# Two-layer graph network and expert block: edge counts and weight products laid out anew in the first stage

## The chip, the cores and the metric

One core of one Trainium2 chip runs the whole program. The metric is the device time of one execution in microseconds (us).

## What is computed

The input `x` has 1250 rows of 768 numbers, and a graph on these rows has 40,000 edges `src -> dst`, sorted by `dst`. A normalised copy of `x` goes through two layers of graph attention; the result is added to `x`; then a block with three attention experts and a projection follows. The change touches only the first stage, which prepares the first layer:

```python
h = layernorm(x)                              # 1250 x 768, padded to 1280 = 10 blocks of 128 rows
xl = h @ W1                                   # 768 x 1024, four heads of 256
alpha_src = einsum('nhc,hc->nh', xl, a_src1)  # the scores: one number per row and head
alpha_dst = einsum('nhc,hc->nh', xl, a_dst1)
skip = h @ Wr1 + br1                          # 768 x 1024
counts[s, d]                                  # how many edges go from s to d, 1280 x 1280
least[d, h] = min of -alpha_src[s, h] over all s with counts[s, d] > 0   # the masks; the softmax needs it
```

## The kernel before

The first stage is the function `prepare`. Five queues (sync, gpsimd, vector, scalar, tensor) run programs of their own, in an order written out by hand, and meet at semaphores. In the profile the engines are called SP, POOL, DVE, ACT and PE.

**Products.** There are ten blocks `b` of 128 rows. For each, PE transposes the normalised rows (`transposes`, L717), ACT copies the result as the high part (`move_xT`, L608), DVE takes the low part (`low_part`, L407), and PE multiplies with `W1` (`ps_w`, the first half of the block) and then with `Wr1` (`ps_s`, the second half): in each half two column parts of 18 matmuls, L741, because every product is made of three (high by high, high by low, low by high). The weights themselves have to be split first, in twelve tiles: `split_high` on ACT (L600) and `split_low` on DVE (L402); tiles 0 to 5 are `W1`, 6 to 11 are `Wr1`. In block 0, PE waits for each tile's low part. When the first half is done DVE takes the row scores (`scores`, L418), ACT moves the product out (`keep`, L627 and L628) and frees `ps_w` for the next block. When the second half is done ACT moves it out too (`take_skip`, L635).

**Counts.** The edges come in 79 groups of 512. A group needs key columns from DVE (`hot`, L435, four instructions), lane columns from ACT (`lanes`, L616 and L620) and one more from POOL (`first_lane`, L342), four matmuls on PE (L689), and an addition into the table on DVE (`add`, L446), which is done two groups later. Buffers hold three groups. In a product block PE has twelve places for a group: `between(n)` stands behind every six matmuls (2 k-tiles of one part).

**Order.** Groups 0 to 7 are counted ahead of all products (`FIRST = 8`); blocks 0 to 4 take twelve groups each, block 5 takes eleven. `COUNT_BLOCKS` is 6. Then a loop for edges that fit no window runs (`count_rest`, at the third place of block 6 on PE), and the table is ready. From it ACT makes a bfloat16 mask of 1280 columns for each source block `s` (`mark_absent`, L640, two buffers), and DVE folds it into the running minimum of four heads (`mask(s)`, L506 for `s` = 0, L509 for the other nine, four instructions each). Blocks 6 to 9 carry two masks each, between which DVE does `scores`, `statistics` and `low_part`; masks 8 and 9 come behind the last block. Then PE transposes the minima, DVE reduces them (L586), four small instructions (L590 to L593) end the stage, and the next stage begins behind a barrier.

Only the queue order ties `scores(b)` to `mask(first)`: on DVE it stands behind it. PE may start the first half of block `b + 1` when `low_part(b + 1)` and `keep(b)` are done, and its second half when `take_skip(b)` is done.

Of the kernel before, what the change touches and what calls it, by code (L numbers as in the profile page):

```python
# [15 lines left out]
P = 128  # L16
NB = 10
# [179 lines left out]
def prepare(nc, x, src, dst, dst_groups, counts, w, w_parts, w_raw, w_skip, skips, skips_raw, a_src, a_dst, b_skip, skip,  # L197
# [7 lines left out]
    F = HC  # L205
    PARTS = [0, BANK]

    FIRST, PER_BLOCK = 8, 12
    REST_GROUP = FIRST + PER_BLOCK + 4
    COUNT_BLOCKS = -(-(GROUPS - FIRST) // PER_BLOCK)  # L210
    OUTSTANDING = 3

    def groups_of(b):
        return range(min(GROUPS, FIRST + b * PER_BLOCK), min(GROUPS, FIRST + (b + 1) * PER_BLOCK))

    with ExitStack() as ctx:
        sb, ps, sem = scope(nc, ctx)
# [100 lines left out]
        def _(pool):  # L318
# [30 lines left out]
            normalize(0)  # L349
            pool.wait_ge(consts, 5)  # L350
            pool.wait_ge(lanes_ready, 1)
            for g in range(FIRST):
                first_lane(g)
                if g == 3:
                    normalize(1)

            pool.memset(xl_0[:, :, HID:HID + 1], 1.0)
            for u in (0, 1):
# [3 lines left out]
            pool.wait_ge(keys_ready, 1)  # L362
            pool.dma_start(bias_f[:, :], b_skip.rearrange("(p c) -> p c", p=P)).then_inc(bias_in, 16)
            pool.memset(three[:, :], 1.0).then_inc(three_set, 1)
            split = Chain(pool, bias_order)
            pool.wait_ge(bias_in, 16)
            for i in range(3):
# [5 lines left out]
            pool.dma_start(spread.rearrange("i p c -> p i c"), bias_parts[:, :, :]).then_inc(spread_out, 16)  # L373
            for b in range(NB):
                for i, g in enumerate(groups_of(b)):
                    first_lane(g)
                    if i == 2 and b == 0:
                        pool.wait_ge(spread_out, 16)
                        pool.dma_start(bias_rows[:, :], spread.rearrange("i p c -> i (p c)")).then_inc(rows_ready, 16)
                    if i == 8 and b + 2 < NB:  # L380
                        normalize(b + 2)
                if len(groups_of(b)) < 9 and b + 2 < NB:
                    normalize(b + 2)

        @block.vector
        def _(dve):
# [152 lines left out]
            dve.wait_ge(base_ready, 1)  # L539
            dve.wait_ge(looped, 1)  # L540
            splits = iter(range(len(tiles)))
            for g in range(FIRST):
                count(g)
                if g == 1:
                    low_part(0)
                if g == 2:
                    statistics(1)
                if g >= 2:
                    split_low(next(splits))
            MASKS = {6: (0, 2), 7: (2, 4), 8: (4, 6), 9: (6, 8)}  # L550
            for b in range(NB):
                for i, g in enumerate(groups_of(b)):
                    count(g)
                    if b == 0 and i < 6:
                        split_low(next(splits))
                    if i == 6:
                        scores(b, (0, 1))
                    if i == 7:
                        scores(b, (2, 3))
                    if i == 5 and b + 2 < NB:  # L560
                        statistics(b + 2)
                    if i == 9:
                        low_part(b + 1)
                    if b == 1 and i == 0:
                        find_rest()
# [6 lines left out]
                if b >= COUNT_BLOCKS:  # L572
                    first, end = MASKS[b]
                    mask(first)
                    scores(b, range(HEADS))
                    if b + 2 < NB:
                        statistics(b + 2)
                    if b + 1 < NB:
                        low_part(b + 1)
                    mask(first + 1)  # L580
            for s in range(MASKS[NB - 1][1], NB):
                mask(s)
            least, score = cols[:, 0, :, :], cols[:, 1, :, :]
# [13 lines left out]
        def _(act):  # L597
# [43 lines left out]
                               ).then_inc(absent_ready, 1)  # L641

            splits = iter(range(len(tiles)))
            split_high(next(splits))
            act.wait_ge(consts, 5)
            act.wait_ge(lanes_ready, 1)
            for g in range(FIRST):
                lanes(g)
                if g == 1:
                    move_xT(0)  # L650

                    act.wait_ge(keys_ready, 1)
                    for i, a in enumerate((a_src, a_dst)):
                        act.dma_start(att[:, i, :], a.rearrange("h c -> (h c)").partition_broadcast(P)).then_inc(att_in, 16)
                if g != 0:
                    split_high(next(splits))
            for b in range(NB):
                for i, g in enumerate(groups_of(b)):
                    lanes(g)
                    if b == 0 and i < 4:  # L660
                        split_high(next(splits))
                    if i == 1 and b:
                        take_skip(b - 1)
                    if i == 7:
                        keep(b)
                    if i == 8:
                        move_xT(b + 1)
# [2 lines left out]
                    mark_absent(0)  # L670
                    mark_absent(1)
                if b >= COUNT_BLOCKS:
                    at = 2 * (b - COUNT_BLOCKS) + 2
                    take_skip(b - 1)
                    mark_absent(at)
                    keep(b)
                    if b + 1 < NB:
                        move_xT(b + 1)
                    mark_absent(at + 1)
            take_skip(NB - 1)  # L680

        @block.tensor
        def _(pe):
# [64 lines left out]
                                n += 1  # L748

            transposes(0)  # L750
            for g in range(FIRST):
                count(g)
            for b in range(NB):
                todo = list(groups_of(b))

# [1814 lines left out]
```

## Time and profile before

| | us |
|---|---|
| median of three runs | 1255.0 |
| lowest and highest | 1251.88 and 1255.17 |
| the profiled execution | 1253.69 |
| its span | 1251.9 |

The span is what the trace covers, and 1.8 us lie around it. Busy shares of the span: PE 92%, DVE 69%, ACT 40%, POOL 15%. All times of the trace count from the start of the span; the stage under study ends at 297.3 us of it. A line of the timeline gives the start, the busy time, the engine, the source line, what is written and from what, and how many instructions were merged; in brackets stands the idle time ahead of it and what ended it. Instructions overlap a little at their ends, so the cost of one in a row of them is taken from start to start.

### The profile page before, as it was taken

Reading aid. Unit: us, or ns where it says so; the run is one execution under the profiler, and the core shown is the slowest. Engines: PE = TensorE matmul, PEld = TensorE weight load, DVE = VectorE, ACT = ScalarE, POOL = GpSimd, SP = SyncE. Lnnn points to the kernel's source line nnn. Section 1 sums busy time; section 2 is a strip of 40 time slices with the busy share of each in tenths; the row PEclk is TensorE's granted clock in tenths of the full one; section 3 lists DMA queues with packets and bytes.
Section 4 is the critical chain, followed back from the end, with each engine's and each line's share of the span. In section 5 each row is a group of like instructions: output and inputs, shape, how many; then the busy total and the mean of one; then the engine's idle time right before and its main releaser. Section 6 shows DMA issues by size and latency. Waiting matters only on the chain. (4 is left out here: it accounts for less than half of the span.)

```text
span 1251.9 us, 17603 instructions
## 1 busy us (share of the span) xinstructions
PE 1155.6 (92%) x6530; PEld 979.1 (78%) x6530; DVE 861.8 (69%) x1795; ACT 498.2 (40%) x911; POOL 185.9 (15%) x259
## 2 busy tenths in 40 slices
PE   2799999995999999999997999699999999999897
PEld 1466667763888888888885888589888988898797
DVE  7988887997899988676666699735543553355243
ACT  4778884231564464011133355423332242224110
POOL 4644442200000000000001132220120020003000
PEclk9799999997999999999997999989999999999899
DMA  7111111232641114212245122220020012003243
GB/s 246 44 64 47 59 66 47 88 149 90 214 136 59 51 46 139 80 64 79 82 135 205 34 76 77 73 92 1 17 98 5 5 47 68 1 14 106 63 156 123
DMA packets 52210, 101.58 MB, mean 81 GB/s; under 512 B 6472, under 2 KB 27052, under 8 KB 52126
## 3 DMA queue, kind: packets, MB, share of 16 engines
q1 hardware_dynamic: 47278, 95.37, 22.6%
q10 hardware_dynamic: 4608, 4.98, 1.1%
q8 instruction: 52, 0.85, 0.3%
q14 instruction: 32, 0.26, 0.1%
q0 software_dynamic: 240, 0.12, 0.1%
HBM read 70.88 MB, written 29.57 MB: 80 GB/s over the span
## 5 line engine op out<-in xcount | busy, mean ns | idle before, releaser
L1129 PE MATMUL banks_m<-xl,weight_m 128*128 128x257 f32 x800 | 177.1, 383 | 3.0 <-DVE weight_m L1008 3.0
L1129 PEld LDWEIGHTS banks_m<-xl,weight_m 128*128 128x128 f32 x800 | 152.2, 191 | 28.4 <-DVE weight_m L1008 6.6
L1728 PE MATMUL banks_x<-xl,part_high 128*128 128x512 f32 (+1 forms) x400 | 101.9, 347 | 4.9 <-DVE part_low L1533 4.9
L1049 ACT ACTIVATE weight_m<-weight_m,src_col 128x512 f32<-128x512 f32 (+1 forms) x120 | 77.0, 650 | 73.6 <-DVE weight_m L999 73.4
L741 PE MATMUL banks<-skips_high,xT 128*128 128x512 f32 x240 | 88.1, 416 | 0.0
L741 PE MATMUL banks<-weight_high,xT 128*128 128x512 f32 x240 | 87.4, 418 | 0.0
L1301 PE MATMUL banks_m<-skips_m,xT_m 128*128 128x512 f32 (+1 forms) x480 | 85.1, 336 | 0.0
L435 DVE TENSOR_SCALAR key_hot<-key_ids,key 128x360 bf16<-128x360 f16 x316 | 83.1, 324 | 0.3 <-DVE key L535 0.3
L1728 PEld LDWEIGHTS banks_x<-xl,part_high 128*128 128x128 f32 x400 | 70.6, 194 | 15.0 <-DVE part_low L1533 5.8
L1301 PEld LDWEIGHTS banks_m<-skips_m,xT_m 128*128 128x128 f32 x480 | 74.4, 190 | 9.4
L1301 PE MATMUL banks_m<-weight_high,xT_m 128*128 128x512 f32 (+1 forms) x320 | 81.0, 340 | 0.0
L689 PE MATMUL banks<-key_hot,lane_hot 128*128 128x360 bf16 x320 | 67.0, 336 | 13.9 <-DVE table L446 9.6
L616 ACT ACTIVATE distance<-lane_ids,minus_lane 128x128 bf16<-128x128 f16 x237 | 77.1, 389 | 4.4 <-PE banks L689 4.4
L999 DVE SCALAR_TENSOR_TENSOR weight_m<-level_m,src_col 128x512 f32<-128x512 f32 (+1 forms) x110 | 71.1, 647 | 8.3 <-PE banks_m L1129 7.6
L1987 PE MATMUL banks_x<-v,prob_T 128*128 128x256 f32 x495 | 67.6, 292 | 5.5 <-DVE prob_T L2197 4.6
L1008 DVE SCALAR_TENSOR_TENSOR weight_m<-weight_m,table 128x512 f32<-128x512 f32 (+1 forms) x120 | 71.2, 594 | 0.2 <-ACT weight_m L1049 0.2
L1987 PEld LDWEIGHTS banks_x<-v,prob_T 128*128 128x128 f32 x495 | 63.7, 199 | 8.6 <-DVE prob_T L2197 7.1
L1957 PE MATMUL banks_x<-w_v_high,tokens 128*128 128x256 f32 x360 | 69.2, 283 | 0.0
L1728 PE MATMUL banks_x<-xl,part_low 128*128 128x512 f32 x200 | 69.0, 345 | 0.0
L1970 PE MATMUL banks_x<-kT,qT 128*128 128x512 f32 (+3 forms) x324 | 66.8, 354 | 0.0
L342 POOL TENSOR_SCALAR lane_hot<-lane_ids,lane_f 128x128 bf16<-128x128 f16 x79 | 52.6, 669 | 84.8 <-PE banks L689 84.6
L689 PEld LDWEIGHTS banks<-key_hot,lane_hot 128*128 128x128 bf16 x320 | 26.4, 102 | 49.1 <-DVE table L446 24.1
(298 smaller groups left out, 2522.9 us busy)
## 6 DMA issues: line engine op xcount, KB each, us to landing
xl_rows<-xl_t SPq DMA_DIRECT2D x10, 514.0 KB, 3.5
xl<-xl_rows SPq DMA_DIRECT2D x4, 1285.0 KB, 7.6
skip<-out_p SPq DMA_DIRECT2D x10, 512.0 KB, 2.9
skip_t_m<-skip SPq DMA_DIRECT2D x10, 512.0 KB, 3.3
w_raw<-in_L_ffn_Wqk SPq DMA_DIRECT2D x6, 768.0 KB, 5.9
xt<-in_x SPq DMA_DIRECT2D x10, 384.0 KB, 3.9
out_m<-in_x SPq DMA_DIRECT2D x10, 384.0 KB, 3.0
skip<-out_m SPq DMA_DIRECT2D x10, 384.0 KB, 2.3
```

Of the source, the lines that this page charges most:

```text
L435: last = dve.tensor_scalar(key_hot[:, u, j, :], key_ids[:, :], key[:, g * GROUP + j:g * GROUP + j + 1], None, ALU.is_equal)
L616: last = act.activation(distance[:, u, j, :], lane_ids[:, :], ACT.Square, bias=minus_lane[:, g * GROUP + j:g * GROUP + j + 1])
L689: last = pe.matmul(of[:, 0:KEYS], lane_hot[:, u, j, :], key_hot[:, u, j, :], start=j == 0, stop=j == GROUP - 1)
L741: last = pe.matmul(to[:, at:at + BANK], left[:, k, :], right[:, k, at:at + BANK], start=(of is w_parts and k == 0 and i == 0), stop=(k == ...
L999: dve.scalar_tensor_tensor(out=weight[n % WEIGHTS][:, 0:wide], in0=level[r % 2][:, 0, 0:wide] if r else first_level[0], scalar=src_col[:, ...
L1008: dve.scalar_tensor_tensor(out=weight[n % WEIGHTS][:, 0:wide], in0=weight[n % WEIGHTS][:, 0:wide], scalar=1.0, in1=table[:, s, first * P:f ...
L1049: act.activation(weight[n % WEIGHTS][:, 0:wide], weight[n % WEIGHTS][:, 0:wide], ACT.Exp, bias=src_col[:, s, head, 1:2]).then_inc(exp_read ...
L1129: last = pe.matmul(sums[r % 2][:, k, 0:HID + 1], weight[n % WEIGHTS][:, k * P:(k + 1) * P], xl[:, head, s, :] if r else xl_0[:, s, :], sta ...
L1301: last = pe.matmul(to[:, n:n + wide], left[:, k, :], right[:, k, n:n + wide], start=(k == 0 and i == 0), stop=(k == HKT - 1 and i == 2))
L1728: last = pe.matmul(sums[r % 2][:, k, bank, 0:columns], of[:, k * P:(k + 1) * P], to[:, s, at:at + columns], start=(s == 0 and i == 0), sto ...
L1957: last = pe.matmul(ps_v[b % 2], left[:, k, b * P:(b + 1) * P], right[2][:, k, :], start=(k == 0 and j == 0), stop=(k == KT - 1 and j == 2))
L1987: last = pe.matmul(ps_y[:, 0:HD], left[:, s, :], right[:, s, :], start=(s == 0 and j == 0), stop=(s == i and j == 2))
```

## The change

`FIRST` now means the groups of block 0, which are nine; none is counted ahead of the products. Blocks 1 to 5 take twelve groups and block 6 takes the last ten, so `COUNT_BLOCKS` becomes 7, and `count_rest` moves on PE to the third place of block 7. The twelve splits of the weights are put between the first groups by the lists `HIGHS` (ACT, ahead of the lanes of each group) and `LOWS` (DVE, ahead of the keys of each group): two splits stand ahead of `low_part(0)`. On POOL the first three lane columns are drawn apart by the bias row's preparation and `normalize(1)`. Blocks 7 to 9 carry three masks each: one ahead of `scores(b)` and two behind `low_part(b + 1)`; mask 9 comes behind the last block.

```diff
--- before.py
+++ after.py
@@ -205,13 +205,16 @@
     F = HC
     PARTS = [0, BANK]
 
-    FIRST, PER_BLOCK = 8, 12
-    REST_GROUP = FIRST + PER_BLOCK + 4
-    COUNT_BLOCKS = -(-(GROUPS - FIRST) // PER_BLOCK)
+    FIRST, PER_BLOCK = 9, 12
+    REST_GROUP = FIRST + 5
+    COUNT_BLOCKS = 1 - (FIRST - GROUPS) // PER_BLOCK
+
+    HIGHS, LOWS = (3, 2, 2, 1, 1, 1, 1, 1, 0), (2, 2, 2, 1, 1, 1, 2, 1, 0)
     OUTSTANDING = 3
 
     def groups_of(b):
-        return range(min(GROUPS, FIRST + b * PER_BLOCK), min(GROUPS, FIRST + (b + 1) * PER_BLOCK))
+        end = FIRST + b * PER_BLOCK
+        return range(min(GROUPS, end - PER_BLOCK if b else 0), min(GROUPS, end))
 
     with ExitStack() as ctx:
         sb, ps, sem = scope(nc, ctx)
@@ -349,10 +352,8 @@
             normalize(0)
             pool.wait_ge(consts, 5)
             pool.wait_ge(lanes_ready, 1)
-            for g in range(FIRST):
-                first_lane(g)
-                if g == 3:
-                    normalize(1)
+            first_lane(0)
+            first_lane(1)
 
             pool.memset(xl_0[:, :, HID:HID + 1], 1.0)
             for u in (0, 1):
@@ -362,6 +363,8 @@
             pool.wait_ge(keys_ready, 1)
             pool.dma_start(bias_f[:, :], b_skip.rearrange("(p c) -> p c", p=P)).then_inc(bias_in, 16)
             pool.memset(three[:, :], 1.0).then_inc(three_set, 1)
+            first_lane(2)
+            normalize(1)
             split = Chain(pool, bias_order)
             pool.wait_ge(bias_in, 16)
             for i in range(3):
@@ -373,8 +376,9 @@
             pool.dma_start(spread.rearrange("i p c -> p i c"), bias_parts[:, :, :]).then_inc(spread_out, 16)
             for b in range(NB):
                 for i, g in enumerate(groups_of(b)):
-                    first_lane(g)
-                    if i == 2 and b == 0:
+                    if g > 2:
+                        first_lane(g)
+                    if i == 4 and b == 0:
                         pool.wait_ge(spread_out, 16)
                         pool.dma_start(bias_rows[:, :], spread.rearrange("i p c -> i (p c)")).then_inc(rows_ready, 16)
                     if i == 8 and b + 2 < NB:
@@ -539,27 +543,23 @@
             dve.wait_ge(base_ready, 1)
             dve.wait_ge(looped, 1)
             splits = iter(range(len(tiles)))
-            for g in range(FIRST):
-                count(g)
-                if g == 1:
-                    low_part(0)
-                if g == 2:
-                    statistics(1)
-                if g >= 2:
-                    split_low(next(splits))
-            MASKS = {6: (0, 2), 7: (2, 4), 8: (4, 6), 9: (6, 8)}
+            MASKS = {7: (0, 3), 8: (3, 6), 9: (6, 9)}
             for b in range(NB):
                 for i, g in enumerate(groups_of(b)):
+                    if b == 0:
+                        for _ in range(LOWS[i]):
+                            split_low(next(splits))
+                        if i == 0:
+                            low_part(0)
+                            statistics(1)
                     count(g)
-                    if b == 0 and i < 6:
-                        split_low(next(splits))
                     if i == 6:
                         scores(b, (0, 1))
                     if i == 7:
                         scores(b, (2, 3))
                     if i == 5 and b + 2 < NB:
                         statistics(b + 2)
-                    if i == 9:
+                    if i == (9 if b else FIRST - 1):
                         low_part(b + 1)
                     if b == 1 and i == 0:
                         find_rest()
@@ -577,7 +577,8 @@
                         statistics(b + 2)
                     if b + 1 < NB:
                         low_part(b + 1)
-                    mask(first + 1)
+                    for s in range(first + 1, end):
+                        mask(s)
             for s in range(MASKS[NB - 1][1], NB):
                 mask(s)
             least, score = cols[:, 0, :, :], cols[:, 1, :, :]
@@ -641,24 +642,22 @@
                                ).then_inc(absent_ready, 1)
 
             splits = iter(range(len(tiles)))
-            split_high(next(splits))
-            act.wait_ge(consts, 5)
-            act.wait_ge(lanes_ready, 1)
-            for g in range(FIRST):
-                lanes(g)
-                if g == 1:
-                    move_xT(0)
-
-                    act.wait_ge(keys_ready, 1)
-                    for i, a in enumerate((a_src, a_dst)):
-                        act.dma_start(att[:, i, :], a.rearrange("h c -> (h c)").partition_broadcast(P)).then_inc(att_in, 16)
-                if g != 0:
-                    split_high(next(splits))
             for b in range(NB):
                 for i, g in enumerate(groups_of(b)):
+                    if b == 0:
+                        for _ in range(HIGHS[i]):
+                            split_high(next(splits))
+                        if i == 0:
+                            act.wait_ge(consts, 5)
+                            act.wait_ge(lanes_ready, 1)
                     lanes(g)
-                    if b == 0 and i < 4:
-                        split_high(next(splits))
+                    if b == 0 and i == 0:
+                        move_xT(0)
+
+                        act.wait_ge(keys_ready, 1)
+                        for j, a in enumerate((a_src, a_dst)):
+                            act.dma_start(att[:, j, :], a.rearrange("h c -> (h c)").partition_broadcast(P)
+                                          ).then_inc(att_in, 16)
                     if i == 1 and b:
                         take_skip(b - 1)
                     if i == 7:
@@ -670,13 +669,14 @@
                     mark_absent(0)
                     mark_absent(1)
                 if b >= COUNT_BLOCKS:
-                    at = 2 * (b - COUNT_BLOCKS) + 2
                     take_skip(b - 1)
+                    at = 3 * (b - COUNT_BLOCKS) + 2
                     mark_absent(at)
                     keep(b)
                     if b + 1 < NB:
                         move_xT(b + 1)
-                    mark_absent(at + 1)
+                    for s in range(at + 1, min(NB, at + 3)):
+                        mark_absent(s)
             take_skip(NB - 1)
 
         @block.tensor
@@ -748,8 +748,6 @@
                                 n += 1
 
             transposes(0)
-            for g in range(FIRST):
-                count(g)
             for b in range(NB):
                 todo = list(groups_of(b))
```

## Rows read from the trace of the kernel before

**Rows 1.** Windows: length, busy us of PE PEld DVE ACT POOL, PEclk, DMA share, GB/s.

```profile
20.00:30.00 10.00, 4.97 (x20) 2.82 (x21) 8.80 (x24) 6.91 (x13) 6.18 (x8) 0.92 0.93 330
30.00:40.00 10.00, 5.22 (x16) 1.57 (x14) 10.00 (x22) 9.87 (x22) 8.21 (x13) 0.50 0.47 185
40.00:50.00 10.00, 9.07 (x36) 6.03 (x37) 10.00 (x24) 9.87 (x22) 6.40 (x10) 0.72 0.02 1
...
74.10:204.90 130.80, 130.15 (x641) 88.20 (x640) 110.88 (x406) 101.70 (x251) 54.99 (x72) 1.00 0.16 56
210.00:290.60 80.60, 73.17 (x316) 56.23 (x314) 74.43 (x122) 25.39 (x26) 7.38 (x6) 0.96 0.28 110
```

**Rows 2.** Timeline of PE: first matmul of blocks 1, 2, 5 and 6.

```profile
74.11 0.52 PE L741 MATMUL banks<-weight_high,xT 128*128 128x512 f32 x1
...
100.47 0.52 PE L741 MATMUL banks<-weight_high,xT 128*128 128x512 f32 x1
...
179.14 0.52 PE L741 MATMUL banks<-weight_high,xT 128*128 128x512 f32 x1
...
204.87 0.40 PE L741 MATMUL banks<-weight_high,xT 128*128 128x512 f32 x1
```

**Rows 3.** Timeline of DVE up to block 1: keys, additions, splits, low part.

```profile
24.63 0.97 DVE L435 TENSOR_SCALAR key_hot<-key_ids,key 128x360 bf16<-128x360 f16 x4
25.52 0.53 DVE L446 TENSOR_TENSOR table<-banks,table 128x360 f32 x1
25.96 1.01 DVE L395 BATCH_NORM_STATS2 stats_p<-xt 128x6 f32<-128x384 f32 x2
...
35.86 1.21 DVE L402 TENSOR_TENSOR weight_low<-weight_raw,weight_high 128x1024 fp32r<-128x1024 f32 x1
37.00 0.97 DVE L435 TENSOR_SCALAR key_hot<-key_ids,key 128x360 bf16<-128x360 f16 x4
...
67.51 0.96 DVE L407 TENSOR_TENSOR xT<-banks,xT 128x768 fp32r<-128x768 f32 x1 [0.58 <-ACT xT L608]
```

**Rows 4.** Timeline of PE: last column part of block 9's second half.

```profile
274.50 0.38 PE L735 MATMUL banks<-bias_rows,three 3*128 3x512 bf16 x1
...
278.88 0.39 PE L741 MATMUL banks<-skips_high,xT 128*128 128x512 f32 x1
```

**Rows 5.** Timeline of ACT between the scores of block 0 and `low_part(1)`.

```profile
63.97 0.39 ACT L627 ACTIVATE xl<-banks 128x256 f32<-128x256 f32 x1 [7.76 <-DVEq L425]
...
66.69 0.79 ACT L608 ACTIVATE xT<-banks 128x768 fp32r<-128x768 f32 x1
```

**Rows 6.** Timeline of DVE in the stretch of the masks.

```profile
212.20 3.27 DVE L506 TENSOR_SCALAR lowest_p<-absent_p,src_col 128x1280 f32<-128x1280 bf16 x4 [1.66 <-ACT absent_p L640]
...
221.22 12.16 DVE L509 SCALAR_TENSOR_TENSOR lowest_p<-absent_p,src_col,lowest_p 128x1280 f32<-128x1280 bf16 x8
...
251.42 0.42 DVE L418 CUSTOM_DVE_ANT_0 unused<-banks,att 128x256 bf16<-128x256 f32 x1
...
257.26 11.79 DVE L509 SCALAR_TENSOR_TENSOR lowest_p<-absent_p,src_col,lowest_p 128x1280 f32<-128x1280 bf16 x8
269.90 0.42 DVE L418 CUSTOM_DVE_ANT_0 unused<-banks,att 128x256 bf16<-128x256 f32 x1 [0.85 <-PE banks L741]
...
273.07 17.64 DVE L509 SCALAR_TENSOR_TENSOR lowest_p<-absent_p,src_col,lowest_p 128x1280 f32<-128x1280 bf16 x12
...
297.13 0.21 DVE L593 SCALAR_TENSOR_TENSOR level<-dst_col,cols_p 128x40 f32<-128x40 f32 x1
```

**Rows 7.** Timeline of PE: two group counts of four matmuls each.

```profile
26.66 0.77 PE L689 MATMUL banks<-key_hot,lane_hot 128*128 128x360 bf16 x4 [1.43 <-ACT lane_hot L620]
29.69 1.38 PE L689 MATMUL banks<-key_hot,lane_hot 128*128 128x360 bf16 x4 [2.26 <-DVE table L446]
```

**Rows 8.** Timeline of DVE and POOL around 29 us: a split beside `normalize(1)`.

```profile
29.11 2.94 POOL L335 TENSOR_SCALAR xt<-xt,stats_p 128x768 f32<-128x768 f32 x1
29.55 1.61 DVE L402 TENSOR_TENSOR weight_low<-weight_raw,weight_high 128x1024 fp32r<-128x1024 f32 x1
```

## Prediction, made before the changed kernel ran

> **What bounds the kernel now.** I read the windows first, then the timelines of PE and DVE. Over the whole span PE is the busiest engine, but the stage that is changed ends at 297.3 us and has three stretches with different limits, so I read each by itself. Up to block 1 the limit is DVE: from 20 to 30 us it is busy for 8.80 of 10 us and from 40 to 50 us for all 10, while PE has 4.97 and 9.07, the latter partly at a granted clock of 0.72 [rows 1]. From block 1 to block 6, 74.1 to 204.9 us, PE is busy for 130.15 of 130.80 us, DVE for 110.88: PE is the limit and DVE has some 20 us to spare [rows 1]. In the stretch of the masks both are nearly full: of 80.6 us PE has 73.17 and DVE 74.43, and PE's gap lies at the end, when only masks are left [rows 1]. So there the two engines are balanced, and the question for any move is on which side of the balance it falls.
>
> **The change part by part.** I follow three dates: the first matmul of block 1, the first matmul of the first block that carries no groups, and the end of the stage. Before they are 74.1, 204.9 and 297.3 us [rows 2, 6].
>
> Step 1, the start. Products can't start before `low_part(0)`, which ends at 24.6 us [rows 3]. The two splits ahead of it fit between the keys (19.8 us) and the copy that it waits for, where DVE idled, so this date stays. From there to the start of `low_part(1)` DVE took 67.5 - 24.6 = 42.9 us, with 0.6 us of idle time in it [rows 3]. In the changed kernel this stretch holds the keys of 9 groups instead of 16, 7 additions instead of 16, 10 splits instead of 12, and the same statistics and scores. One group's keys cost 25.52 - 24.63 = 0.89 us, an addition 25.96 - 25.52 = 0.44 us, a split 37.00 - 35.86 = 1.14 us [rows 3]. That removes 6.2 + 4.0 + 2.3 = 12.5 us: DVE has done its list at 24.6 + 42.9 - 0.6 - 12.5 = 54.4 us, and the keys of group 8, the last of block 0, an addition earlier, at 54.0 us. PE has by then done all but group 8 (0.5 us) and the last column part, bias and 18 matmuls, from 274.50 to some 279.1 us before, 4.6 us [rows 4]. So block 1 starts at 59.1 us. Beside it runs the chain of `low_part(1)`: scores done at 53.0 us, then on ACT what took from 63.97 to 67.5 us before (keep, lanes, copy), 3.5 us [rows 5], and 0.9 us on DVE: 57.4 us, hidden by 1.7 us. If that cover goes, block 1 is late by what is over. The weights land in time in either order, and POOL, whose bias row is needed only by the second half near 41 us, has several us to spare; both cost nothing. Step 1 brings block 1 forward by 15.0 us, with 11 groups still undone that were done before.
>
> Step 2, the middle. PE is the limit and stays it, since each full block has the same list. Blocks 1 to 4 took (179.14 - 74.11) / 4 = 26.3 us each and block 5, with eleven groups, 204.87 - 179.14 = 25.7 us [rows 2], so a group more or less is 0.5 us. Now five full blocks and one with ten groups follow block 1: 130.8 + 26.2 - 0.5 = 156.5 us. The first block without groups starts at 59.1 + 156.5 = 215.6 us, 10.7 us later than before. The wait for `count_rest` is the same: it has the same place of PE.
>
> Step 3, the masks. Before, 297.3 - 204.9 = 92.5 us passed from that date to the end, with four product blocks; now three. PE loses a block, DVE loses only one set of scores, statistics and low part, since ten masks remain ten. So I add up DVE's list, from the same date: mask 0 starts at 212.20 - 204.87 = 7.3 us; up to the next mask 221.22 - 212.20 = 9.0 us; three masks instead of two, 12.16 us for eight instructions and half of 11.79 us for four more, 18.0 us; scores and low part 257.26 - 251.42 = 5.8 us; three masks 17.6 us; scores 273.07 - 269.90 = 3.2 us; then masks 7 to 9, reductions and the rest as before, 297.34 - 273.07 = 24.3 us [rows 6]. The sum is 85.2 us, 7.3 us less than before. PE's need is smaller: before, 269.9 - 204.9 = 65.0 us up to the scores of block 9 [rows 2, 6] for three and a half blocks, now some 46.5 us for two and a half, while DVE comes to these scores only at 57.7 us. PE thus waits 11 us in this stretch. ACT adds a wait: its `take_skip(7)` now stands behind the marking of mask 4, which wants mask 2 done (28.4 us of this count), and PE's second half of block 8 waits for it until 31 us, though it could start at 27 us. Behind it PE has the transposes of block 9; all of it ends at 40 us, when `low_part(9)` comes, so it falls in PE's 11 us and costs nothing.
>
> The sum: end at 215.6 + 85.2 = 300.8 us against 297.3 us, **3.5 us later**. Later stages are the same and start behind a barrier; the stores of the table now leave some 30 us before the end of the stage, beside DVE work, and are small beside that. The profiled execution took 1253.7 us, so 1257.2 us is its counterpart; the median of the three runs lies 1.3 us higher, and with it the forecast is **1258.5 us**. Put in one sentence: 11 groups leave a stretch in which DVE is the limit, but a whole product block leaves the masks, where it was free cover, and goes into the stretch where DVE idles 5 us per block.
>
> What the trace doesn't show is bounded. The first block's matmuls among splits: the four matmuls of a group took 0.77 us at 26.7 us and 1.38 us at 29.7 us [rows 7]; the latter is the 1.2 GHz level, with a granted clock of 0.50 [rows 1], the former 2.4 GHz. Where PE works in bursts with gaps the clock may be at either. At best the first block costs nothing by this (PE has 11 us to spare before group 8, and from 40 to 50 us the clock rose to a mean of 0.72 once products ran [rows 1]); at worst the last 5.1 us of block 0 run at half rate, +5.1 us. I take nothing: the nearest rows are those of 40 to 50 us, where products stand between splits as they will here, and where the clock rises. Splits beside POOL: one took 1.61 us instead of 1.21 beside `normalize(1)` [rows 8], and this collision exists in both orders; the difference lies between -1 us (the splits miss it) and +1 us.
>
> The row shows that the split starts 0.4 us after POOL's instruction and ends before it. The Trainium skill, "SBUF — State Buffer", section on the two sides of ports, says instead that a vector instruction with two SBUF inputs and a GpSimd instruction that reads SBUF exclude each other, and that the later one waits for the whole of the other. By that rule a split that meets `normalize(1)` in the new order would start only after it, and the stage would end about 1.9 us later still, near 1260.4 us; by the row it is 1258.5 us.
>
> **The rivals.** (a) PE, not DVE, sets the stretch of the masks. Then the stage ends at 215.6 + 46.5 + (297.3 - 269.9) = 289.5 us, 7.8 us earlier, 1247 us. It decides if three masks with scores and low part fit in a product block of 18.5 us, that is if a mask instruction costs under 1.1 us. For it speaks that PE was full there; against it that 36 of these instructions took 1.5 us whatever ran beside them [rows 6]. (b) The clock: PE stays at 1.2 GHz through most of block 0, because splits feed it in bursts. The last part after group 8 then takes 10.2 instead of 5.1 us, and block 1 starts at 64 us: the stage ends 8.6 us later than before, 1263.6 us. For it speaks the stretch from 30 to 40 us, where counts alone left the granted clock at 0.50 [rows 1]; against it that products bring PE twice that work. The Trainium skill, "TensorE: Matmul & The Clock Gate", section "HAM oscillation", says that waits between bursts of matmuls can return the clock to the lower level, each return paid anew; rows 7 agree that it fell between 26.7 and 29.7 us. (c) The front is worth more than I count: group 8's keys come earlier by the collisions with POOL that now miss the keys and splits, and DVE's list has shorter waits; worth at most 3 us, which gives 1255.5 us, no change. (d) The change doesn't do what it says if products wait for the last splits anyway; in that case the time is that of the forecast, as it already takes every split as serial on DVE.
>
> **How the numbers follow.** A measurement of this kernel can tell about 0.3%, 3.8 us, from no change. The forecast (+1 to +6 us) has 0.60, with its middle just under that limit, so about 0.32 of it is same and 0.28 slower. (b) with a part or all of its price has 0.17, all slower. (c) and what is near it has 0.14, same. (a), or a front better by over 7 us than my sum, has 0.09, faster. So faster 0.09, same 0.46, slower 0.45; the prediction in words is "a little slower, at the edge of what can be told". The range goes from 1252.0 (most of c) to 1264.0 us (b), and leaves out (a) and tails.
>
> **What would show each step.** Step 1: the first matmul of block 1 at 59 us, DVE without gaps from 25 to 54 us. Step 2: 156.5 us from there to the first block without groups, PE full. Step 3: mask instructions still at 1.5 us without a gap, PE with gaps of 4 us and 5 us in the second halves of blocks 8 and 9, and 85 us to the end. The prediction is wrong if block 1 starts before 55 us (then there is no loss) or after 62 us, or if DVE shows idle time between masks.

## The result and the profile after

The changed kernel takes 1259.1 us (median of six runs, 1257.1 to 1261.3) against 1254.5 us before; the ratio is 1.0042, with a 95% interval from 1.0029 to 1.0055. So it is slower, by 4.6 us between the medians, where 3.5 us were forecast. (One of the six runs of before took 1477 us and is left out of the ratio; without it their median is 1254.0 us and the difference 5.1 us.) The profiled execution's span grew from 1251.9 to 1257.1 us.

The windows of the changed kernel show three stretches again (length, busy time of PE, PEld, DVE, ACT and POOL, PEclk, DMA share, GB/s): block 0 from the end of the first low part, blocks 1 to 6, and the masks.

```profile
24.40:53.20 28.80, 24.05 (x93) 15.39 (x93) 28.59 (x76) 19.23 (x39) 20.12 (x22) 0.94 0.36 128
60.50:217.00 156.50, 155.38 (x764) 105.34 (x763) 130.91 (x482) 120.52 (x296) 64.78 (x85) 1.00 0.16 56
217.00:295.40 78.40, 63.05 (x259) 48.33 (x257) 70.88 (x111) 22.46 (x22) 3.69 (x3) 0.90 0.24 94
```

DVE has 28.59 of 28.80 us in the first, PE 155.38 of 156.50 in the second. In the third PE has lost its balance with DVE [rows 1]: 63.05 us of 78.40, against 70.88 for DVE.

The first matmuls of block 1 and of block 7, the first one without groups, on PE's timeline, beside [rows 2]:

```profile
60.51 0.39 PE L741 MATMUL banks<-weight_high,xT 128*128 128x512 f32 x1
...
216.99 0.40 PE L741 MATMUL banks<-weight_high,xT 128*128 128x512 f32 x1
```

DVE's timeline in the stretch of the masks, beside [rows 6]:

```profile
224.31 3.27 DVE L510 TENSOR_SCALAR lowest_p<-absent_p,src_col 128x1280 f32<-128x1280 bf16 x4 [1.66 <-ACT absent_p L641]
...
233.34 18.05 DVE L513 SCALAR_TENSOR_TENSOR lowest_p<-absent_p,src_col,lowest_p 128x1280 f32<-128x1280 bf16 x12
...
257.15 17.63 DVE L513 SCALAR_TENSOR_TENSOR lowest_p<-absent_p,src_col,lowest_p 128x1280 f32<-128x1280 bf16 x12
274.69 0.42 DVE L422 CUSTOM_DVE_ANT_0 unused<-banks,att 128x256 bf16<-128x256 f32 x1
...
277.86 17.64 DVE L513 SCALAR_TENSOR_TENSOR lowest_p<-absent_p,src_col,lowest_p 128x1280 f32<-128x1280 bf16 x12
...
301.92 0.21 DVE L594 SCALAR_TENSOR_TENSOR level<-dst_col,cols_p 128x40 f32<-128x40 f32 x1
```

Three packets of twelve mask instructions follow each other with only scores and low part between them. The scores of block 9 start at 274.69 us with no wait for PE; before, they had waited 0.85 us for it [rows 6]. The stage ends at 302.1 us.

| | before | forecast | after |
|---|---|---|---|
| block 1 starts | 74.1 | 59.1 | 60.5 |
| from there to the first block without groups | 130.8 | 156.5 | 156.5 |
| from there to the end of the stage | 92.5 | 85.2 | 85.1 |
| end of the stage | 297.3 | 300.8 | 302.1 |
| what follows in the span | 954.6 | 954.6 | 955.0 |

### The profile page after: what moved, and what is told of

Read it like the earlier page. It is cut to its first block and busy times, and to the rows that moved or that the text cites. A ratio compares the mean times of both kernels' runs of the same rounds, so it can differ in the third digit from the quotient of the medians.

```text
span 1257.1 us, 17605 instructions
## 1 busy us (share of the span) xinstructions
PE 1158.2 (92%) x6530; PEld 982.0 (78%) x6530; DVE 861.3 (69%) x1795; ACT 498.7 (40%) x911; POOL 186.7 (15%) x259
## 3 DMA queue, kind: packets, MB, share of 16 engines
HBM read 70.88 MB, written 29.57 MB: 80 GB/s over the span
## 5 line engine op out<-in xcount | busy, mean ns | idle before, releaser
L741 PE MATMUL banks<-skips_high,xT 128*128 128x512 f32 x240 | 91.2, 430 | 0.0
L1299 PE MATMUL banks_m<-skips_m,xT_m 128*128 128x512 f32 (+1 forms) x480 | 85.1, 336 | 0.0
L689 PE MATMUL banks<-key_hot,lane_hot 128*128 128x360 bf16 x320 | 63.4, 321 | 7.3 <-DVE table L450 4.6
L1968 PE MATMUL banks_x<-kT,qT 128*128 128x512 f32 (+3 forms) x324 | 66.8, 354 | 0.0
L1299 PEld LDWEIGHTS banks_m<-weight_high,xT_m 128*128 128x128 f32 x320 | 55.4, 188 | 7.3
```

The source lines that it names most:

```text
L741: last = pe.matmul(to[:, at:at + BANK], left[:, k, :], right[:, k, at:at + BANK], start=(of is w_parts and k == 0 and i == 0), stop=(k == ...
L1299: last = pe.matmul(to[:, n:n + wide], left[:, k, :], right[:, k, n:n + wide], start=(k == 0 and i == 0), stop=(k == HKT - 1 and i == 2))
L1968: last = pe.matmul(ps_a[:, n:n + wide], left[:, c, i * P:(i + 1) * P], right[:, c, n:n + wide], start=(c == 0 and j == 0), stop=(c == CT - ...
```

## The experiments

All times below are of one kernel's own profile where they are dates within the stage. The first product starts between 23.8 and 24.8 us in the profiles of the new front, which no edit here explains, so two dates of different kernels say nothing about a difference well under 1 us; where it matters, the start is given. A ratio is that to the kernel before, with its 95% interval.

**1. Lanes of group 8 ahead of the move-out.** The date that missed most was block 1. PE's timeline of the changed kernel names a wait that my sum didn't have:

```profile
53.17 0.39 PE L741 MATMUL banks<-skips_high,xT 128*128 128x512 f32 x1
55.20 0.77 PE L689 MATMUL banks<-key_hot,lane_hot 128*128 128x360 bf16 x4 [1.63 <-ACT lane_hot L621]
55.90 0.38 PE L735 MATMUL banks<-bias_rows,three 3*128 3x512 bf16 x1
```

and ACT's shows why they are late, `keep` (L628, L629) waits for the scores with the lanes queued behind it:

```profile
52.13 0.38 ACT L628 ACTIVATE xl<-banks 128x256 f32<-128x256 f32 x1 [9.34 <-DVEq L429]
52.41 1.02 ACT L629 ACTIVATE xl_t<-banks 128x1024 f32<-128x1024 f32 x1
53.32 0.98 ACT L617 ACTIVATE distance<-lane_ids,minus_lane 128x128 bf16<-128x128 f16 x3
54.33 0.61 ACT L621 ACTIVATE lane_hot<-distance,one 128x384 bf16<-128x384 bf16 x1
```

```diff
-                    if i == 7:
+                    if i == (7 if b else 8):
                         keep(b)
```

> The changed kernel, with one edit on ACT: in block 0 the lanes of group 8 are made before the product is moved out (keep), not behind it. Theory (DVE sets block 0, and group 8 waited 1.6 us on PE for its lanes only because keep waits for the scores): group 8 is counted as soon as its keys are there, at 53.3 us, and block 1 starts at 58.6 us instead of 60.5; everything behind keeps its length, so the stage ends 1.9 us earlier, at 300.2 us, and the kernel is 1.9 us faster than the changed one. Rival (the last part of block 0 is late for another reason, the clock or low_part(1)): block 1 stays at 60 us or later and nothing is gained.

Measured: 1.0028 (1.0017 to 1.0040), median 1258.0 us; span 1255.8 us, 1.3 us less than the changed kernel's. PE's wait became

```profile
53.85 0.78 PE L689 MATMUL banks<-key_hot,lane_hot 128*128 128x360 bf16 x4 [0.25 <-DVE table L450]
...
59.18 0.40 PE L741 MATMUL banks<-weight_high,xT 128*128 128x512 f32 x1
```

and block 1 started at 59.2 us, the stage ended at 300.8 us. The first product started at 24.4 us in both. The wait was the missed term: 1.3 us of the 1.9 expected came. The rest has two parts that the expectation left out. PE was busy with k-tiles until 53.6 us. And a group's matmuls write over the bank whose sum DVE adds into the table two groups later, so they wait for that addition too, which stands on DVE behind the group's own keys:

```profile
52.37 0.98 DVE L439 TENSOR_SCALAR key_hot<-key_ids,key 128x360 bf16<-128x360 f16 x4
53.26 0.53 DVE L450 TENSOR_TENSOR table<-banks,table 128x360 f32 x1
```

The keys of group 8 end at 53.3 us, the addition of group 6 at 53.8 us, and the matmuls start at 53.85 us. The rival falls. By span and stage the gain is plain; between the two intervals alone it could not be told.

**2. Masks at half their price, in the changed kernel.** The cut leaves out part of the computation: masks 1 to 9 fold only half of the columns and mask 0 takes every edge as present.

```diff
-                        last = dve.tensor_scalar(lowest[:, h, :], absent[0][:, :], score, None, ALU.subtract)
+                        last = dve.tensor_scalar(lowest[:, h, :], absent[0][:, :], 0.0, score, ALU.mult, ALU.subtract)
...
-                        last = dve.scalar_tensor_tensor(out=lowest[:, h, :], in0=absent[s % 2][:, :], scalar=score,
-                                                        in1=lowest[:, h, :], op0=ALU.subtract, op1=ALU.min)
+                        last = dve.scalar_tensor_tensor(out=lowest[:, h, 0:NPAD // 2], in0=absent[s % 2][:, 0:NPAD // 2], scalar=score,
+                                                        in1=lowest[:, h, 0:NPAD // 2], op0=ALU.subtract, op1=ALU.min)
```

> The changed kernel with masks 1 to 9 folded over half of their 1280 columns (and mask 0 as if every edge were there), so part of the minimum is left out and a mask costs DVE half. Theory (DVE alone sets the stretch of the masks in the changed kernel): the scores of block 9 come when PE is ready, 46.5 us after the first block without groups instead of 57.9, and the three last masks are 8.8 us shorter: 65 us to the end instead of 85.4, the stage 20 us shorter. Rival (PE sets the stretch): only the last three masks show, 8.8 us.

Measured: the stage ended at 283.5 us, 18.6 us earlier; block 7 began at 217.5 us, so the stretch of the masks took 66.0 us instead of 85.1, 19.1 us less. DVE's timeline:

```profile
264.10 0.42 DVE L422 CUSTOM_DVE_ANT_0 unused<-banks,att 128x256 bf16<-128x256 f32 x1 [2.99 <-PE banks L741]
...
267.27 9.64 DVE L513 SCALAR_TENSOR_TENSOR lowest_p<-absent_p,src_col,lowest_p 128x640 f32<-128x640 bf16 x12
```

Now DVE waits for the product of block 9, and it comes 264.1 - 217.5 = 46.6 us after block 7's start: that is PE's own need, 46.5 us by the sum. With full masks the same date lay 57.7 us behind. The difference, 11 us, is what DVE adds up to this date in the changed kernel.

**3. The same cut in the kernel before.**

> The kernel before, with masks 1 to 9 folded over half of their columns (and mask 0 as if every edge were there), the same cut in the computation as in the changed kernel's counterpart, which ended 18.8 us earlier in its stage. Theory (before, PE's products hide all masks but the last three): only those three get shorter, the stage ends 9 us earlier, near 288.5 us. Rival (DVE set this stretch before too): 18 to 20 us earlier here as well.

Measured: the stage ended at 289.2 us, 8.2 us earlier. The scores of block 9 kept their date: 269.74 - 204.68 = 65.1 us after block 6's first matmul, 65.0 before. DVE only waits longer for them:

```profile
269.74 0.43 DVE L418 CUSTOM_DVE_ANT_0 unused<-banks,att 128x256 bf16<-128x256 f32 x1 [6.19 <-PE banks L741]
...
272.91 9.64 DVE L509 SCALAR_TENSOR_TENSOR lowest_p<-absent_p,src_col,lowest_p 128x640 f32<-128x640 bf16 x12
```

The cut takes 8.0 us out of three masks (17.64 to 9.64 us). So of the nine masks that were cut only the last three showed in the kernel before; the other six were hidden beside products. In the changed kernel 19.1 of some 24 us showed, until PE set the date of block 9's scores again. The pair settles rival (a) against it, and shows the mechanism of step 3.

**4. The old front with the new balance.** Eight groups ahead, eleven in block 0, ten in blocks 1 to 6, three masks in blocks 7 to 9.

```diff
-    FIRST, PER_BLOCK = 8, 12
-    REST_GROUP = FIRST + PER_BLOCK + 4
-    COUNT_BLOCKS = -(-(GROUPS - FIRST) // PER_BLOCK)
+    FIRST, PER_BLOCK = 8, 10
+    REST_GROUP = FIRST + PER_BLOCK + 6
+    COUNT_BLOCKS = 7
...
+        start = FIRST + b * PER_BLOCK + (1 if b else 0)
+        return range(min(GROUPS, start), min(GROUPS, FIRST + (b + 1) * PER_BLOCK + 1))
...
-            MASKS = {6: (0, 2), 7: (2, 4), 8: (4, 6), 9: (6, 8)}
+            MASKS = {7: (0, 3), 8: (3, 6), 9: (6, 9)}
```

> The kernel before with its old front (eight groups ahead of the products), but the new balance behind it: eleven groups in block 0, ten in each of the blocks 1 to 6, and three masks in each of the blocks 7 to 9. Theory: block 1 near 73 us, six blocks of 25.2 us, the first block without groups at 224 us, then 85.4 us to the end: 309.6 us, 12.3 us later than the kernel before. With the 7.8 us of the other half it should add up to what the whole change measured in the stage, +4.8 us. Rival (the new balance is neutral): the end stays within 2 us of 297.3.

Measured (one run, 1266.5 us): block 1 at 75.0 us, block 7 at 225.4 us, the end of the stage at 310.5 us, 13.2 us later than the kernel before; 85.1 us for the masks, as in the changed kernel. Block 1 was 2 us later than I expected. A part of this is the clock: the granted clock was 0.50 from 68.4 to 71.2 us, where it was 1.00 in the kernel before, and two matmuls took 1.06 us that took 0.63 us a little later:

```profile
68.52 1.06 PE L744 MATMUL banks<-skips_high,xT 128*128 128x512 f32 x2
...
72.04 0.63 PE L744 MATMUL banks<-skips_high,xT 128*128 128x512 f32 x2
```

From the group behind DVE's last wait to block 1 PE took 75.0 - 66.8 = 8.2 us, in the kernel before 74.1 - 67.0 = 7.1 us with one group (0.5 us) more, so I estimate 1.6 us for this fall. What made the clock fall isn't shown. The new balance by itself costs some 12 us: blocks 1 to 6 took 150.4 us where blocks 1 to 5 took 130.8, and the masks 85.1 instead of 92.5.

**5. The new front with the old balance, first try.** Blocks 1 to 5 take fourteen groups, with two at places 1 and 4 of PE; blocks 6 to 9 carry two masks each.

```diff
-    FIRST, PER_BLOCK = 9, 12
+    FIRST, PER_BLOCK = 9, 14
...
-            MASKS = {7: (0, 3), 8: (3, 6), 9: (6, 9)}
+            MASKS = {6: (0, 2), 7: (2, 4), 8: (4, 6), 9: (6, 8)}
...
-                    at = 3 * (b - COUNT_BLOCKS) + 2
+                    at = 2 * (b - COUNT_BLOCKS) + 2
...
-                    for s in range(at + 1, min(NB, at + 3)):
+                    for s in range(at + 1, min(NB, at + 2)):
...
-                    if n < len(todo):
-                        count(todo[n])
-                    if n == 7 and b + 1 < NB:
+                    for _ in range(2 if b and n in (1, 4) else 1):
+                        if todo:
+                            count(todo.pop(0))
+                    if n == (6 if 0 < b < COUNT_BLOCKS else 7) and b + 1 < NB:
```

> The changed kernel's front (products begun at once, nine groups in block 0), but the old balance behind it: blocks 1 to 5 take fourteen groups each (two at the places 1 and 4, transposes at place 6), and blocks 6 to 9 carry two masks each. Theory (the front gains, and the loss is the fourth mask block that went to the middle): block 1 at 60.5 us, five blocks of 27.3 us, block 6 at 197 us, then 92.5 us to the end: 289.5 us, 12.6 us earlier than the changed kernel and 7.8 us earlier than the kernel before. Rival (the loss lies in the front, by the clock or by the splits): the stage ends no earlier than 297 us and the kernel is no faster than the one before.

Measured: 1.0236 (1.0218 to 1.0253), 1283.2 us; the stage ended at 326.6 us. A clear miss, 37 us. The rival as I put it isn't shown either, as the front was the same as before. The timelines of DVE and PE in block 2 have the cause:

```profile
108.11 0.42 DVE L422 CUSTOM_DVE_ANT_0 unused<-banks,att 128x256 bf16<-128x256 f32 x1 [2.71 <-PE banks L741]
...
109.50 1.66 DVE L439 TENSOR_SCALAR key_hot<-key_ids,key 128x360 bf16<-128x360 f16 x4
```

```profile
107.69 0.39 PE L741 MATMUL banks<-weight_high,xT 128*128 128x512 f32 x1
111.65 0.78 PE L689 MATMUL banks<-key_hot,lane_hot 128*128 128x360 bf16 x4 [3.58 <-DVE table L450]
```

DVE's `scores` stand behind the keys of group number 6 of a block. With doubled places PE is only at its group 7 when the product is ready, so DVE waits 2.71 us for the product, with the keys of group 7 queued behind, and then PE waits 3.58 us for these and for the addition behind them. A block took 34.2 us, 6.9 us more than expected: besides the 3.58 us this block has two more waits, of 0.45 and 1.22 us, and behind the long wait matmuls at half their rate from 112.4 to 115.7 us (3.3 us for what took 1.8 us at 122.9 us). I had moved groups on one engine without moving what the others tie to the same group numbers.

**6. The same with the order mended.** Transposes back at place 7; scores, move-out, copy and low part two groups later in blocks 1 to 5.

```diff
-                    if i == 6:
+                    if i == (8 if b else 6):
                         scores(b, (0, 1))
-                    if i == 7:
+                    if i == (9 if b else 7):
                         scores(b, (2, 3))
...
-                    if i == (9 if b else FIRST - 1):
+                    if i == (11 if b else FIRST - 1):
...
-                    if i == 7:
+                    if i == (9 if b else 7):
                         keep(b)
-                    if i == 8:
+                    if i == (10 if b else 8):
                         move_xT(b + 1)
```

> The changed front with six group blocks and two masks per block again, fourteen groups in blocks 1 to 5, but with scores, move-out, copy and low part moved two groups back in these blocks, so that DVE doesn't ask for the product before PE has it. Theory (the first try of this balance failed by its order alone: DVE waited up to 2.9 us for the product with the keys of the next group queued behind): blocks of 27.3 us, first block without groups at 197 us, end at 289.5 us, 7.8 us earlier than the kernel before. Rival (fourteen groups are too many for DVE or the three buffers): blocks of 30 us and more, end after 297 us.

Measured: 0.9974 (0.9963 to 0.9984), median 1251.7 us: faster than both kernels. The stage ended at 296.4 us, 0.9 us earlier than before where 7.8 were expected. Block 1 began at 60.75 us, block 6 at 201.5 us: 28.2 us a block instead of 27.3. In each of these blocks PE has one wait of 0.8 to 1.1 us, for example

```profile
138.28 0.77 PE L689 MATMUL banks<-key_hot,lane_hot 128*128 128x360 bf16 x4 [0.82 <-DVE table L450]
```

which makes 4.4 of the missing 6.9 us. Another 2.4 us lie from the start of block 6 on, 94.9 us instead of 92.5: block 6 took 20.5 us instead of 19.5, with 0.70 us of wait for the keys of `count_rest`, and 1.4 us went in the last transposes, which ran slower:

```profile
289.91 4.08 PE L773 MATMUL banks<-ident,lowest_p 128*128 128x128 f32 x20 [1.35 <-DVE cols_p L587]
```

In the kernel before:

```profile
292.25 2.68 PE L774 MATMUL banks<-ident,lowest_p 128*128 128x128 f32 x20 [1.35 <-DVE cols_p L586]
```

So the front does gain, but fourteen groups in a block leave so little slack that not all of the gain arrives.

**7. With the lanes of group 8 first.** The edit of experiment 1 on top of it (`keep(b)` at group 8 of block 0).

> The same with the lanes of group 8 ahead of the move-out of block 0. Theory: another 1.3 us, as this edit alone gave: end near 288.2 us.

Measured: 0.9967 (0.9956 to 0.9977), median 1250.2 us; stage to 294.1 us, 2.3 us less. Of these 0.95 us lie ahead of the first product, which started at 23.83 us instead of 24.78; what the edit gave is the 1.3 us that were expected.

**8. Keys of group 8 before the last scores of block 0.**

```diff
-                    if i == (9 if b else 7):
+                    if i == (9 if b else 8):
                         scores(b, (2, 3))
```

> The same again, and in block 0 the scores of heads 2 and 3 come behind the keys of group 8 on DVE. Theory (group 8's keys are what block 1 waits for; scores, move-out, copy and low part then need 4.7 us beside the 5.1 us that PE has left): block 1 starts 1.3 us earlier, near 57.6 us, end near 287 us, 10 us earlier than the kernel before. Rival (low_part(1) becomes the last to arrive): no gain over the run without it, block 1 waits for it.

Measured: 0.9964 (0.9950 to 0.9977), stage to 294.3 us, block 1 at 58.7 us: no gain over experiment 7 that the times can tell. Counted from the first product, block 1 came 0.4 us earlier (34.3 us instead of 34.7). The keys were there 1.8 us earlier by the same count, and `low_part(1)` ended at 56.4 us, in time, so the rival isn't shown either: PE itself, from its count of group 7 at 50.7 us on through transposes, two k-tiles, group 8 and the last part, was now the last.

**9. The second doubled place behind the transposes.** Experiment 7's kernel with `n in (1, 9)`, scores at groups 7 and 8, `keep` at 8 and the copy at 9.

```diff
-                    for _ in range(2 if b and n in (1, 4) else 1):
+                    for _ in range(2 if b and n in (1, 9) else 1):
```

> The version with six group blocks of fourteen and the lanes of group 8 first, but the second doubled place of PE moved from place 4 to place 9, behind the transposes, and scores, move-out and copy one group earlier. In the version before it, each of the four middle blocks showed 0.82 us of PE waiting for keys right behind the transposes, and lasted 28.1 us instead of 27.3. Theory (the doubled place drew the buffers empty just when DVE has its scores): the waits go, the stage ends some 4 us earlier, near 290 us, and the kernel takes 0.992 to 0.995 of the time before. Rival (DVE has no slack left in a block of fourteen): the wait only moves to another place and the blocks stay at 28.1 us.

Measured: 0.9955 (0.9942 to 0.9969), median 1248.7 us, the lowest of all; yet the interval overlaps that of experiment 7, and the span is the same, 1248.5 us against 1248.4. The blocks still take (199.4 - 59.0) / 5 = 28.1 us, and the wait is now one for ACT:

```profile
138.75 0.77 PE L689 MATMUL banks<-key_hot,lane_hot 128*128 128x360 bf16 x4 [0.48 <-ACT lane_hot L621]
```

The rival was right in the main: the wait moves, though it is shorter, 0.4 to 0.5 us. Where the other 0.3 us of a block went isn't traced.

## Why the prediction was right or wrong, point by point

**Step 1, the front: direction and mechanism right, the last wait missed.** DVE is the limit there, and its list was done a little before the sum said: keys of group 8 finished at 53.3 us (54.0 forecast), the addition behind them at 53.8 us (54.4). But I let group 8 start with its keys. I had written down the chain of ACT behind the scores, "keep, lanes, copy", and used it for `low_part(1)` alone; the lanes in its middle are those of group 8, which PE waits for. So its matmuls began at 55.2 us instead of 54.0, behind a wait of 1.6 us, and the rest of the block took 5.3 us instead of 5.1: together the 1.4 us by which block 1 was late. Experiment 1 takes the wait out and gets 1.3 us back. There a second slip of the sum shows, smaller: it took the date of the keys, where group 8 waits for the addition behind them as well, which its own list had 0.4 us later.

**Step 2, the middle:** 156.5 us forecast, 156.5 measured. The idle time of DVE there, 5 us per block in the prediction, is (130.80 - 110.88) / 5 = 4.0 us by its own row [rows 1]; no term uses it.

**Step 3, the masks:** 85.2 forecast, 85.1 measured. PE's gaps came where the sum had them, ahead of the second halves of blocks 8 and 9, both put down to `take_skip`, but they were shorter, 2.9 and 3.3 us where 4 and 5 were forecast:

```profile
247.90 0.39 PE L735 MATMUL banks<-bias_rows,three 3*128 3x512 bf16 x1 [2.86 <-ACT out_p L636]
...
271.29 0.39 PE L735 MATMUL banks<-bias_rows,three 3*128 3x512 bf16 x1 [3.32 <-ACT out_p L636]
```

The end doesn't hang on them, since the first half of block 9 was done at 268.0 us and DVE came to its scores at 274.7 us. DVE did idle twice between masks, 0.50 and 1.73 us, each time for ACT's copy ahead of a low part. By its letter that is a sign of being wrong that the prediction named; but waits of 0.55 and 1.73 us stood there before the change too, and lie in its terms of 9.0 and 5.8 us. Experiments 2 and 3 show the mechanism itself.

**The reason in one sentence** holds by experiment 4 (the new balance alone: +13.2 us, of which the clock took an estimated 1.6) and experiments 6 to 9 (the new front with the old number of mask blocks: 0.9 to 3.2 us less in the stage). The two halves don't simply add up to +4.8 us, since the second needs fourteen groups per block, and these have the waits named there.

**The unknowns.** For the clock of block 0 I took nothing. The profile gives a mean of 0.94 from 24.4 to 53.2 us. From 46.7 to 50.5 us it was 0.57, and up to some 30 us matmuls took longer than later ones of the same size, though the granted clock of 24.4 to 30.0 us stands at 1.00:

```profile
25.44 1.05 PE L741 MATMUL banks<-weight_high,xT 128*128 128x512 f32 x2
...
34.86 0.63 PE L741 MATMUL banks<-weight_high,xT 128*128 128x512 f32 x2
```

Neither stretch cost anything, since PE waited for DVE behind both, 0.37 us at 33.8 us and 0.48 us at 50.7 us. Rival (b) had its condition in part and not its price. For the collision with POOL I took nothing either, by the row. The timelines of DVE and POOL show what happened where they met:

```profile
26.29 2.36 DVE L406 TENSOR_TENSOR weight_low<-weight_raw,weight_high 128x1024 fp32r<-128x1024 f32 x2
28.56 1.55 DVE L439 TENSOR_SCALAR key_hot<-key_ids,key 128x360 bf16<-128x360 f16 x4
```

```profile
26.70 5.04 POOL L338 TENSOR_SCALAR xt<-xt,stats_p 128x768 f32<-128x768 f32 x1
```

Two splits took 2.36 us, as if alone, and `normalize(1)` 5.04 us instead of 2.94 [rows 8], some 2 us more, about as long as the splits still ran beside it; the keys behind them took 1.55 us instead of 0.97. The 1.9 us that I had worked out for DVE by the rule of the Trainium skill, "SBUF — State Buffer", section "SBUF: two separate sides", did not come: the instruction that got longer was POOL's, which nobody waited for, and DVE lost some 0.6 us. By that rule a split that comes later would wait for the whole of POOL's instruction. The second of the two didn't, starting at 27.4 us, nor did the one beside `normalize(2)`, which started 2 us into it and took its usual time:

```profile
45.94 3.11 POOL L338 TENSOR_SCALAR xt<-xt,stats_p 128x768 f32<-128x768 f32 x1
```

```profile
47.97 1.22 DVE L406 TENSOR_TENSOR skips_low<-skips_raw,skips_high 128x1024 fp32r<-128x1024 f32 x1
```

Rival (c) had nothing to it beyond the 0.7 us that DVE was early, and rival (d) doesn't apply: products began at 24.4 us, between the splits.

**The size.** The stage ended 1.3 us later than forecast: the missed wait and its rest gave 1.4 us, and the masks 0.1 us back. Another 0.4 us came behind the stage, not explained. That the median of 1259.1 us lies only 0.6 us from the forecast of 1258.5 is in part luck: I had added 1.3 us for the distance from the profiled execution to the median, and in the changed kernel this was 0.2 us.

## What to carry to other kernels

Before work is moved from a stretch where one engine is the limit, ask what else the number of blocks carries: here eleven groups left a full DVE, but a whole product block, PE time that hid two masks for nothing, left with them. A stretch in which two engines are in balance is the worst place to take cover from; count there the list of each engine by itself, and check a balance by halving the price of one side in both kernels, as it shows at once which side is free. And an item that waits for several producers, here keys, two kinds of lanes and an addition, must have a date from each of them: the wait that I missed stood in a chain that I had written down for another purpose.

## What the runs showed of the hardware that was not expected

The clock at the end of the stage isn't the same for the same work: the last twenty transposes, behind the same masks and the same gap of 1.35 us, took 2.68 us before and after the change and 4.08 us in experiment 6, where the granted clock was 0.50 from 290 to 293 us; before, it was 1.00 from 292 to 295 us. It goes with the kernel: they took 3.9 to 4.1 us in all five kernels with fourteen groups a block (experiments 5 to 9) and 2.7 us in the others. That is worth 1.4 us, as much as the wait of experiment 1. What decided it isn't shown.

A DVE instruction with two inputs in SBUF beside a POOL instruction that reads SBUF had three outcomes here: started 0.4 us after POOL's, it took 1.61 us instead of 1.21 [rows 8]; started 2 us after, both took their usual time; and where one had begun 0.4 us before POOL's and a second followed it at once, both took their usual time and POOL's took 5.04 us instead of 2.94. What sets these apart isn't shown, and the ends of POOL's instructions are rough.
